# Score banks of an attention and feed-forward kernel taken two by two in turn, one instruction for two heads, and a new order of the steps

## The diff under test

The four score banks become two pairs, sc0 and sc1. Each `s1` and `s2`, in the order in which they stand, takes the other pair, whichever kind it is, and waits for the reader of that pair's last use. Maxima and exponentials of a pair of heads are one instruction over 1024 elements of each partition instead of two over 512, and semaphores count 8 for a batch instead of 16. Two copies wait for `applied` of two batches before. The five stages of the order become eight, each with beginnings of its own for all batches, and all ticks are new.

```diff
@@ BEGIN and AT (a step of batch b stands in its engine's queue in the order of BEGIN[stage][b] + AT[stage][step]) @@
-    "head": [0, 414, 917, 1515, 1947, 2364, ...],
-    "maxima": [2647, 3080, 3494, 3931, 4371, 4803, ...],
-    "heads": [3277, 3713, 4128, 4557, 4994, 5418, ...],
-    "norm": [3896, ...],  "ffn": [4170, ..., 10658],
+    "load": [0, 431, 7409, 7686, 8436, ...],
+    "head": [27577, 28638, 31018, 32575, 33681, 34958, ...],
+    "maxima": [31468, 32596, 33679, 34862, 36105, 37257, ...],
+    "heads": [34093, 35015, 36068, 37351, 38464, 39699, ..., 53458],
+    "bounce": [33249, ...],  "norm": [35619, ...],
+    "ffn": [35738, 36884, ..., 51848, 55075, 58061, 59294],
+    "tail": [39622, 40470, ..., 59327, 60577, 66605, 69168],
-    "head": {..., "part2": 2271, "v": 2290, "spill": 2336, "v_copy": 2357, "stack": 2410, ...},
-    "maxima": {"max_0": 0, "max_1": 40, "s1_0": 65, "s1_1": 110, "max_2": 169, "s1_2": 194, ...},
-    "heads": {"s2_0": 0, "s2_1": 72, "exp_0": 89, "s2_2": 143, "exp_1": 148, "pv_0": 148, ...},
+    "head": {"spill": 0, "stack": 636, "part3": 938, "xT": 1057, ..., "part2": 1853, "v_copy": 2036},
+    "maxima": {"max_stack": 0, "max_0": 536, "max_1": 708, "s1_0": 709, "s1_1": 852, "max_2": 955, ...},
+    "heads": {"s2_0": 0, "s2_1": 165, "exp_0": 252, "s2_2": 265, "s2_3": 377, "exp_1": 393, ...},
+    "bounce": {"pv_spill": 0, "den_load": 199, "pv_load": 293, "norm": 1899, "pv_copy": 2233, "recip": 2454},
+    "tail": {"stats4": 0, "rstd4": 95, "down": 100, "down_copy": 364, "add4": 466, ..., "store": 913, "apply4": 1215},
@@ -77,6 +82,14 @@
 
     def due(tick, name):
         return DUE[name].get(tick)
+
+
+    PAIR = {}
+    for tick in TICKS:
+        for kind in ("s1", "s2"):
+            for s in range(H // 2):
+                if (b := due(tick, f"{kind}_{s}")) is not None:
+                    PAIR[kind, b, s] = len(PAIR) % 2
 
     def landed(n, b):
 
@@ -170,8 +183,7 @@
         hb = ring(2, "hb", [P, CHUNKS, N])
         hw = ring(2, "hw", [P, 4, N])
 
-        s1p = [psum(f"s1p{u}", [P, TT, N]) for u in range(2)]
-        s2p = [psum(f"s2p{u}", [P, TT, N]) for u in range(2)]
+        sc = [psum(f"sc{r}", [P, 2, TT, N]) for r in range(2)]
         pvp = psum("pvp", [P, 2, N])
         bank_a = psum("bank_a", [P, 512])
         bank_d = [psum(f"bank_d{n}", [P, 512]) for n in range(2)]
@@ -345,7 +357,7 @@
                         sp.dma_start(dst, parts[:, 1, 0:slots, :]).then_inc(qk_spilled[b % 2], DMA)
                 if (b := due(tick, "stack")) is not None:
                     if b >= RING:
-                        sp.wait_ge(s2_done, H * (b - RING + 1))
+                        sp.wait_ge(s2_done, X * (b - RING + 1))
                     sp.wait_ge(qk_spilled[b % 2], landed(6, b))
                     for u in range(2):
                         rows = slice(64 * u, 64 * u + ROWS)
@@ -400,6 +412,7 @@
 
             a_empty = None
             d_empty = [None, None]
+            sc_empty = [None, None]
 
             def turn(empty):
                 if empty is not None:
@@ -409,35 +422,35 @@
 
                 if s == 0:
                     pe.wait_ge(qk_stacked[b % 2], landed(4, b))
-                if b or s:
-                    pe.wait_ge(max_done, H * b + 2 * s)
+                pair = PAIR["s1", b, s]
+                turn(sc_empty[pair])
                 q, k = qs[b % RING], ks[b % RING]
                 for c in range(TT):
                     for u in range(2):
                         rows = slice(64 * u, 64 * u + ROWS)
-                        mm = pe.matmul(s1p[u][:, c, :], q[rows, s, c * P:(c + 1) * P], k[rows, s, :], start=True, stop=True)
-                        if c == TT - 1:
-                            mm.then_inc(s1_done, 1)
+                        mm = pe.matmul(sc[pair][:, u, c, :], q[rows, s, c * P:(c + 1) * P], k[rows, s, :], start=True, stop=True)
+                mm.then_inc(s1_done, 1)
+                sc_empty[pair] = (max_done, X * b + s + 1)
 
             def s2(b, s):
                 if s == 0:
                     pe.wait_ge(max_stacked[b % 2], landed(2, b))
                     if b == 0:
                         pe.wait_ge(minus_load, DMA * 2 * RING)
-                if b or s:
-                    pe.wait_ge(exp_done, H * b + 2 * s)
+                pair = PAIR["s2", b, s]
+                turn(sc_empty[pair])
                 q, k = qs[b % RING], ks[b % RING]
                 for c in range(TT):
                     for u in range(2):
                         rows = slice(64 * u, 64 * u + ROWS_MAX)
-                        mm = pe.matmul(s2p[u][:, c, :], k[rows, s, c * P:(c + 1) * P], q[rows, s, :], start=True, stop=True)
-                        if c == TT - 1:
-                            mm.then_inc(s2_done, 1)
+                        mm = pe.matmul(sc[pair][:, u, c, :], k[rows, s, c * P:(c + 1) * P], q[rows, s, :], start=True, stop=True)
+                mm.then_inc(s2_done, 1)
+                sc_empty[pair] = (exp_done, X * b + s + 1)
 
             def pv(b, n):
 
                 g, tt = n // 2, n % 2
-                pe.wait_ge(exp_done, H * b + 4 * n + 4)
+                pe.wait_ge(exp_done, X * b + 2 * n + 2)
                 if n == 0:
                     pe.wait_ge(v_copied, b + 1)
                     if b:
@@ -563,13 +576,12 @@
             for tick in TICKS:
                 for s in range(X):
                     if (b := due(tick, f"exp_{s}")) is not None:
-                        for u in range(2):
-                            k = 2 * s + u
-                            act.wait_ge(s2_done, H * b + k + 1)
-                            if b and u == 0 and s % 2 == 0:
-                                act.wait_ge(pv_done, 4 * (b - 1) + s // 2 + 1)
-                            nc.scalar.activation(pr[:, k, :], s2p[u][:].rearrange("p c n -> p (c n)"),
-                                                 ACT.Exp, scale=SCALE).then_inc(exp_done, 1)
+                        act.wait_ge(s2_done, X * b + s + 1)
+                        if b and s % 2 == 0:
+                            act.wait_ge(pv_done, 4 * (b - 1) + s // 2 + 1)
+                        nc.scalar.activation(pr[:, 2 * s:2 * s + 2, :].rearrange("p k n -> p (k n)"),
+                                             sc[PAIR["s2", b, s]][:].rearrange("p u c n -> p (u c n)"),
+                                             ACT.Exp, scale=SCALE).then_inc(exp_done, 1)
                 if (b := due(tick, "max_copy")) is not None:
                     act.wait_ge(maxT_done, b + 1)
                     if b >= 2:
@@ -608,6 +620,8 @@
                     nc.scalar.copy(pv_sb[b % 2][:], pvp[:]).then_inc(pv_copied, 1)
                 if (b := due(tick, "proj_copy")) is not None:
                     act.wait_ge(proj_done, b + 1)
+                    if b >= 2:
+                        act.wait_ge(applied[2], TT * (b - 1))
                     nc.scalar.copy(flat(proj[b % 2]), bank_d[0][:, 0:N]).then_inc(proj_copied, 1)
                 if (b := due(tick, "apply2")) is not None:
                     if b >= 2:
@@ -640,6 +654,8 @@
                     nc.scalar.copy(rwT[b % 2][:], bank_a[0:E, 0:N]).then_inc(wT_copied, 1)
                 if (b := due(tick, "down_copy")) is not None:
                     act.wait_ge(down_done, b + 1)
+                    if b >= 2:
+                        act.wait_ge(applied[4], TT * (b - 1))
                     nc.scalar.copy(flat(down[b % 2]), bank_d[0][:, 0:N]).then_inc(down_copied, 1)
                 if (b := due(tick, "apply4")) is not None:
                     if b >= 2:
@@ -692,11 +708,11 @@
             for tick in TICKS:
                 for s in range(X):
                     if (b := due(tick, f"max_{s}")) is not None:
-                        for u in range(2):
-                            dve.wait_ge(s1_done, H * b + 2 * s + u + 1)
-                            if s == 0 and u == 0 and b >= 2:
-                                dve.wait_ge(mrest_done, b - 1)
-                            nc.vector.tensor_reduce(mx[b % 2][:, :, u, s], s1p[u][:], AX.X, ALU.max).then_inc(max_done, 1)
+                        dve.wait_ge(s1_done, X * b + s + 1)
+                        if s == 0 and b >= 2:
+                            dve.wait_ge(mrest_done, b - 1)
+                        nc.vector.tensor_reduce(mx[b % 2][:, :, :, s].rearrange("p c u -> p u c"), sc[PAIR["s1", b, s]][:],
+                                                AX.X, ALU.max).then_inc(max_done, 1)
                 if (b := due(tick, "stats1")) is not None:
                     dve.wait_ge(x_load[b % 4], DMA * (b // 4 + 1))
                     stats(1, b, x_sb[b])
@@ -818,7 +834,7 @@
                     nc.gpsimd.tensor_tensor(parts[:, :, 2, :], rest[:], parts[:, :, 1, :], ALU.subtract).then_inc(part3_done, 1)
                 if (b := due(tick, "msplit")) is not None:
                     m, p3, r = mx[b % 2], mp[b % 2], mrest[b % 2]
```

(15 more changed lines are left out.)

## What the kernel has to compute

```python
def attn(x, w_qkv, w_out):                  # x: 16 x 256 x 128
    q, k, v = heads(x @ w_qkv)              # 16 heads, d = 8
    a = softmax(einsum('bhnd,bhmd->bhnm', q, k) / sqrt(128))
    return merge(einsum('bhnm,bhmd->bhnd', a, v)) @ w_out
def ffn(x, ...):                            # 8 experts of 64, 2 taken per token, and a shared one of 128
    w = softmax of the 2 largest of (x @ Wr + bias), 0 elsewhere
    h = silu(x @ Wg) * (x @ Wu)
    return sum over experts of w * (h @ Wd) + silu(x @ Sg) * (x @ Su) @ Sd
x = x + layernorm(attn(layernorm(x)))
x = x + layernorm(ffn(layernorm(x)))
```

## Where the time went without the edit

| what | value |
|---|---|
| median of three runs | 432.55 us (432.0 to 432.62) |
| profiled execution | 434.49 us, span 432.4 us |
| PE busy | 353.4 us, 82% |
| DVE busy | 315.0 us, 73% |
| ACT busy | 278.2 us, 64% |
| GpSimd busy | 203.6 us, 47% |
| first and last store issued | 149.5 and 430.1 us |

### Its profile

One profiled execution on the slowest core, in us unless ns is written; L12 is line 12 of the kernel. 1 busy time (PEld: TensorE's weight loads), 2 busy tenths in 40 slices (PEclk: granted clock), 3 DMA queues, 4 the chain that ended last, 5 costly groups with the idle time before them and its releaser, 6 DMA issues.

```text
span 432.4 us, 9813 instructions
## 1 busy us (share of the span) xinstructions
PE 353.4 (82%) x3072; PEld 211.5 (49%) x3072; DVE 315.0 (73%) x885; ACT 278.2 (64%) x642; POOL 203.6 (47%) x521
## 2 busy tenths in 40 slices
PE   2435696779989998999898989899989899887582
PEld 1302132345656565656465656456555555546362
DVE  5156647589878989898989798898888887344431
ACT  3401556677758887878687868687878767663231
POOL 5303102435427474746373736464636355445634
PEclk9999998699989999999999999999999999898788
DMA  3693616363644546555545363646454612121120
GB/s 104 158 176 59 150 19 169 45 180 79 162 98 145 129 137 137 153 121 142 132 145 128 115 142 113 139 125 139 124 137 134 128 62 66 49 85 53 36 63 24
DMA packets 55458, 48.65 MB, mean 113 GB/s; under 512 B 7256, under 2 KB 50264, under 8 KB 55408
## 3 DMA queue, kind: packets, MB, share of 16 engines
q1 hardware_dynamic: 55408, 48.04, 45.1%
HBM read 28.52 MB, written 19.01 MB: 110 GB/s over the span
## 4 chain that ended last, share of the span: by engine, by line
PE 32%; DMA 22%; SPq 15%; issue 9%; ACT 8%; DVE 8%; POOL 5%; POOLq 0%; ACTq 0%; DVEq 0%
DMA ks<-qk_dram 15%; PE pvp L449 8%; DVE mx L699 5%; PE s1p L418 5%; DMA qk_dram<-parts 5%; SPq L342 5%; PE bank_d L528 4%; SPq L345 4%; PE bank_a L487 4%; PE bank_d L529 3%; PE s2p L433 3%; ACT pr L571 3%; SPq L352 2%; ACT x L560 2%; PE bank_d L547 2%
## 5 line engine op out<-in xcount | busy, mean ns | idle before, releaser
L699 DVE TENSOR_REDUCE mx<-s1p 128x2 f32<-128x512 f32 x256 | 163.8, 682 | 44.7 <-PE s1p L418 44.4
L571 ACT ACTIVATE pr<-s2p 128x512 f32<-128x512 f32 x256 | 139.0, 597 | 31.6 <-PE s2p L433 29.2
L418 PE MATMUL s1p<-ks,qs 48*128 48x256 bf16 x512 | 54.8, 296 | 37.3 <-DVE mx L699 22.8
L449 PE MATMUL pvp<-pr,va 128*32 128x256 f32 x1024 | 72.5, 404 | 0.0
L528 PE MATMUL bank_d<-x3T,wg_sb 128*128 128x256 f32 x160 | 56.0, 433 | 4.9 <-DVE hb L777 2.4
L433 PE MATMUL s2p<-qs,ks 51*128 51x256 bf16 x512 | 52.9, 286 | 4.5 <-ACT pr L571 3.8
L418 PEld LDWEIGHTS s1p<-ks,qs 48*128 48x128 bf16 x512 | 16.4, 97 | 70.8 <-DVE mx L699 36.6
L865 POOL TENSOR_TENSOR hw<-hb,rwb 128x256 f32<-128x256 f32 x64 | 45.8, 730 | 7.6 <-DVE hb L777 6.9
L529 PE MATMUL bank_d<-x3T,wu_sb 128*128 128x256 f32 x160 | 49.0, 389 | 0.0
L802 POOL TENSOR_TENSOR vareps<-mv,eps 128x2 f32<-128x2 f32 x64 | 12.9, 202 | 73.7 <-DVE mv L690 73.7
L771 DVE SCALAR_TENSOR_TENSOR ha<-th,bank_d 128x256 f32<-128x256 f32 x80 | 32.7, 409 | 19.7 <-ACT th L635 19.6
(11 more groups left out here) (77 smaller groups left out, 470.4 us busy)
## 6 DMA issues: line engine op xcount, KB each, us to landing
rwb<-rw_dram SPq DMA_DIRECT2D x32, 256.0 KB, 3.9
qk_dram<-parts SPq DMA_DIRECT2D x32, 192.0 KB, 2.6
qs<-qk_dram SPq DMA_DIRECT2D x32, 192.0 KB, 4.3
ks<-qk_dram SPq DMA_DIRECT2D x32, 192.0 KB, 4.7
qk_dram<-parts SPq DMA_DIRECT2D x32, 128.0 KB, 2.3
pv_dram<-pv_sb SPq DMA_DIRECT2D x16, 256.0 KB, 2.1
x_sb<-in_L_attn_x_dram SPq DMA_DIRECT2D x16, 128.0 KB, 3.7
qk_dram<-parts SPq DMA_DIRECT2D x32, 64.0 KB, 2.0
```

Source lines behind the costliest of these rows:

```text
L418: mm = pe.matmul(s1p[u][:, c, :], q[rows, s, c * P:(c + 1) * P], k[rows, s, :], start=True, stop=True)
L449: mm = pe.matmul(pvp[32 * j:32 * j + 32, g, :], values[:, X * c + 4 * g + j, 32 * tt:32 * tt + 32], pr[:, k, c * N:(c + 1) * N], start=(tt ...
L571: nc.scalar.activation(pr[:, k, :], s2p[u][:].rearrange("p c n -> p (c n)"), ACT.Exp, scale=SCALE).then_inc(exp_done, 1)
L699: nc.vector.tensor_reduce(mx[b % 2][:, :, u, s], s1p[u][:], AX.X, ALU.max).then_inc(max_done, 1)
```

## A guess before measuring

No single engine bounds full flow, but queues that hand work to each other; DVE paces the ramp. Ramp -13, steady state -8, drain +2 us: 432.5 - 19 = 413 us, range 399 to 431.

## Measured

Change in run time: -7.1%.

The changed kernel took 401.35 us (399.65 to 402.42, four runs) against 432.27 us before, a ratio of 0.929 with a 95% interval of 0.9258 to 0.9322: 30.9 us less. The forecast was 413 us with a range of 399 to 431.

What follows compares the result with a forecast made beforehand.

Steps and rivals of the forecast that it cites:

- The step on the ramp: Ramp, four batches: DVE sets the pace, its 0.70 us idle goes; 8 pairs x 0.4 us a batch, -13 us.
- The step on the steady flow: Full flow, some 8 batches: shorter instructions and no wait for ks save 1.0 us each, -8 us.
- The lead of ks: Full flow: the new order gives the ks load about one batch more lead over its first score matmul.
- The step on the instructions: Maxima and exponentials, 1024 elements: 1.22 us DVE, 1.02 ACT; 0.07 us x 128, 9 us per engine, perhaps half on path.
- The step on the drain: End of the kernel: feed-forward runs later behind the scores, more of it left alone, +2 us.
- The way to the other side: Score banks: maxima and exponentials block each other, 0.25 us x 128 pairs, drain 5 us more: 439 us; slower 0.16.

## Looking back

### Why the prediction was right, and where it was wrong

The kernel went from 432.27 to 401.35 us; forecast were 413 us, faster, with a range of 399 to 431. The direction and the range held; the gain was 31 us instead of 19.

**The main cause.** The score banks taken in turn and the new order work together, and neither does it alone. "Own pairs" are here a kernel without turns, in which the scores for maxima always take one pair of banks and those for exponentials the other. With the one instruction for two heads in all of them, the old order with own pairs took 429.85 us, the new order with own pairs 429.7 us, the turns in the old order 422.8 us, and both together 401.35 us. The new order with own pairs and two instructions took 434.6 us, 0.6% more than before. The reason is in PE's waits at its scores. Before, PE lost 13.8 us there to ks coming back from DRAM and 26.6 us to banks that their readers (the maxima on DVE, the exponentials on ACT) had not yet read. The new order alone cuts the first to 0.4 us but raises the second to 49.2 us. With turns and the one instruction the second falls to 18.5 us while the first stays at 1.2. The turns in the old order leave 19.0 us for the readers, but also 11.6 us for ks.

What makes the new order need the turns can be counted in the traces of the two kernels with own pairs and one instruction. A score stands directly behind one of its own kind in PE's queue at 20 of 255 places in the new order, 11 of them exponentials, and at 8 in the old order, one of them an exponential. PE waited at every one of them, 25.6 us in the new order and 10.5 us in the old. In full flow of the new order with own pairs one such wait ended at 222.56 us: PE, and everything behind in its queue, had stood 1.12 us until ACT had read the exponential score just ahead. With the places where one other group of matmuls stands between, they are 37 places with 32.6 us and 13 places with 11.8 us. The 20.8 us between these are the whole rise of the waits for readers from the old order to the new, from 23.7 to 44.5 us. With turns, the same 37 places cost 7.7 us.

The Trainium skill, "Perfetto Trace Analysis", Optimizing Tensor Performance, asks for this: independent matmul groups "should rotate through different PSUM banks" so that one group's evacuation overlaps the next group's matmuls. The traces agree in the new order (28 us) and hardly in the old one behind batch 0.

**The step on the ramp was right in its mechanism for little more than one batch.** It said that DVE sets the pace there, that 0.70 us of idle behind each 1.29 us of maxima would go through the first four batches, and priced that at 13 us. The beat of 1.99 us became 1.18 us for as long as only maxima scores were due, 13 of the 32 pairs of heads; then the exponential scores set in, and pauses of 0.71 us came back. Batch 0 is where the turns alone are seen: its maxima were copied 5.0 us earlier with turns in the old order and 6.3 us earlier in the new. Up to the copy of the maxima of batch 5 the changed kernel gained 18.5 us. The one instruction brought 3.1 us of them (old order, own pairs), the new order 1.6 us more, the turns 10.2 us in the kernel that took turns up to there only. The last 3.6 us separate that kernel from the changed one, with the same order and pairs nearly up to there; they go with PE's clock, 0.70 against 1.00 between 69 and 80 us, which the sum left out. So the 13 us came near the right size in part by luck.

**The step on the steady flow had the right sum, and left out what it took.** It gave 8 us for some eight batches to shorter instructions and to a vanished wait for ks, and nothing to the turns there; 11.2 us were measured over ten batches, from the copy of the maxima of batch 5 to that of batch 15. The instruction brought 2 us of it: 213.3 instead of 215.4 us with the order and the pairs of before. The wait for ks did vanish, but that earned nothing by itself: in the new order with own pairs those batches took 216.5 us. The turns alone earned nothing either, 214.3 us in the old order. Only both made it 204.2 us. With turns stopped at batch 6 it was 216.7 us again, and the kernel took 417.9 us, 16.6 us more than with turns throughout. I had taken the turns for a matter of the ramp because the two kinds of score mostly alternate in full flow; 74 of the 255 neighbours in the new order are of one kind, 70 in the old one. That number says little, as what counts is how many of them stand directly behind each other. The lead of ks was forecast as about one batch. Before, PE's first score began at the very landing of ks in 13 of 16 batches; in the changed kernel ks had been there 0.5 to 11.4 us in all but the first two, less than the 20.4 us of a batch and yet enough.

**The step on the instructions was right.** The forecast was 1.02 and 1.22 us for 1024 elements, 0.07 us less than two instructions, half of 9 us on the path. Measured were 1.023 and 1.220 us; two instructions in the changed kernel cost 404.7 us, 3.3 us more, and in the old order one instruction alone brought 3.4 us, somewhat over a third of the 9 us. The Trainium skill, same page, Optimizing Scalar/DVE Operations, names an overhead for each instruction on PSUM of about 125 ns on DVE and 51 ns on ACT. The measured savings, 70 ns on DVE (8.9 us over 128) and 66 ns on ACT (8.4 us over 128), are little over half of the one figure and more than the other, and the measured ones decide.

**The step on the drain had the wrong sign.** More feed-forward work left alone at the end was to cost 2 us; from the last maxima to the end it took 3.9 us less. More work was in fact left there: PE was busy 49.54 of the last 65.85 us, and 47.87 of the last 69.73 us before.

```profile
362.67:432.40 69.73, 47.87 (x312) 31.89 (x310) 26.97 (x104) 29.97 (x74) 33.92 (x81) 0.85 0.17 51
```

```profile
332.95:398.80 65.85, 49.54 (x352) 36.52 (x344) 31.78 (x131) 32.44 (x77) 41.15 (x98) 0.94 0.23 65
```

(Stretch, length, busy us of PE, its weight loads, DVE, ACT, GpSimd, then granted clock; the upper row is of the kernel before, the lower one of the changed kernel.) But PE's idle time there fell from 21.9 to 16.3 us and its granted clock rose from 0.85 to 0.94. From the last copy of maxima to the end it took 69.2 us with own pairs in the new order, 69.9 us with turns in the old and 66.2 us with both, so that here too it takes the two together.

**The way to the other side.** Shared pairs were to let an exponential hold back a maximum, at 0.25 us for each of 128 pairs, and a deeper pipeline was to cost 5 us; the 439 us given for it do not come out of its terms, as 413 + 32 + 5 is 450 us. The holding back happens, and costs little: 6.4 us of PE's idle time stand against such waits, a fifth of those 32 us.

**What stays open.** Between the old and the new order, both with turns and one instruction, lie 21 us by the medians and 23.7 us by the spans. PE's wait for ks is 10.4 us of the latter and its busy time 7.6 us; which moves of the new order bring the rest, and how much of the busy time is the clock, was not isolated.

### What to carry to other kernels

When one wait in an in-order queue is removed, look at the next one behind it before booking the gain: the new order with its earlier loads brought nothing here until the banks behind them were doubled in effect, and was worth 21 us with them. Two sets of banks owned by two kinds of work are single buffers for each; handing the same banks out in queue order, whoever is next, took no more memory here and helped where two of a kind stand directly behind each other, so count those places first. Test the parts of such a change both alone and together, as each alone can look worthless.

### What the runs showed of the hardware

PE's lower clock takes a part in the ramp. The sixteen pv matmuls of a step took 1.00 to 1.07 us in full flow. In the kernel before they took 1.93 us at 70.09 us, where the granted clock reads 0.50, the lower of the two levels, 1.2 and 2.4 GHz:

```profile
70.09 1.93 PE L449 MATMUL pvp<-pr,va 128*32 128x256 f32 x16
```

```profile
70.00:72.10 2.10, 2.10 (x20) 0.73 (x20) 1.32 (x4) 1.91 (x5) 0.69 (x3) 0.50 0.59 168
```

The same sixteen took the same 1.93 us at 50.38 us, although the column of the granted clock says 1.00 around there; early in a run that column should be read beside durations.

```profile
50.38 1.93 PE L449 MATMUL pvp<-pr,va 128*32 128x256 f32 x16
```

Between 70 and 80 us the granted clock was 0.67 before:

```profile
70.00:80.00 10.00, 6.09 (x50) 2.71 (x48) 6.20 (x14) 6.01 (x13) 3.89 (x13) 0.67 0.75 154
```

and 1.00 after:

```profile
70.00:80.00 10.00, 8.64 (x111) 4.07 (x104) 7.92 (x9) 7.80 (x12) 1.17 (x3) 1.00 0.47 137
```

PE was idle longer in the first, but which led to which is not shown. The clock can also differ where the program does not: the kernel with turns up to batch 6 has the same order and pairs as the changed kernel until about 130 us, and its clock was 0.70 between 69 and 80 us where the changed kernel's was 1.00. Its batch 5 came 3.6 us later, more than a tenth of the whole gain, so a few us between two single traces need not be the effect of an edit.

The number of PE's matmuls is the same before and after, 3072. Of the 9.8 us by which its busy time fell, 7.4 us lie outside batches 5 to 15, in the ramp and the drain, where the granted clock of either kernel is below 1.00 in places. How much of them is the clock was not measured by itself.
